# Tail of the edge MLP loop on two blocks at once, partial sums spread over 66 tiles, TensorE two tiles ahead

**Trace summary.** The page is one execution under the profiler, slowest core; times in us unless marked ns, Lnnn a source line. Parts: engine busy times, 40 slices in busy tenths (PEclk is TensorE's granted clock), DMA queues, the critical chain, the costliest instruction groups (busy, mean ns, idle before and its releaser), DMA issues. The chain is left out here.

```text
span 5089.5 us, 107318 instructions
## 1 busy us (share of the span) xinstructions
PE 3682.9 (72%) x21821; PEld 2569.2 (50%) x21821; DVE 3170.9 (62%) x8127; ACT 2502.4 (49%) x6755; POOL 3094.3 (61%) x3284
## 2 busy tenths in 40 slices
PE   4666666666666666649996677877777777777785
PEld 1333333333333333335555566666666666666664
DVE  4777777777777777741113566666666666666666
ACT  4566666666666666631101344444444444454443
POOL 3377777777777777720000577766767667676672
PEclk9755555555555555559997899989999999999998
DMA  9511111111111111136771444434334343343442
GB/s 326 204 52 26 52 52 52 33 46 52 52 52 26 52 52 52 26 137 260 283 288 50 122 116 112 123 105 124 110 109 123 107 124 110 108 123 107 124 112 70
DMA packets 420542, 541.04 MB, mean 106 GB/s; under 512 B 91660, under 2 KB 353548, under 8 KB 407484
## 3 DMA queue, kind: packets, MB, share of 16 engines
q1 hardware_dynamic: 314988, 374.70, 21.9%
q0 software_dynamic: 105168, 162.77, 12.8%
HBM read 438.34 MB, written 98.81 MB: 106 GB/s over the span
## 5 line engine op out<-in xcount | busy, mean ns | idle before, releaser
L1492 POOL DMA_INDIRECT store<-p_table,store x1612 | 1521.1, 944 | 1278.0 <-ACT store L1411 803.4
L676 POOL DMA_INDIRECT store<-rel_table,store x1612 | 1520.9, 943 | 553.4 <-issue 490.9
L700 PE MATMUL ps<-store 128*65 128x128 f32 x3224 | 1052.3, 438 | 485.0 <-DMA store<-rel_table,store 335.2
L700 PEld LDWEIGHTS ps<-store 128*65 128x65 f32 x3224 | 498.8, 213 | 851.8 <-DVE arena L750 594.7
L1543 PE MATMUL ps<-store,ident 128*128 128x128 f32 x3224 | 708.4, 303 | 272.7 <-DVE store L1635 260.2
L1643 DVE TENSOR_TENSOR arena<-arena,ps 128x128 f32 x1612 | 463.0, 287 | 703.4 <-PE ps L1553 506.9
L1423 ACT ACTIVATE store<-ps 128x128 f32<-128x128 f32 x1612 | 448.9, 278 | 755.1 <-PE ps L1546 720.4
L640 ACT CAST arena<-ps 128x392 fp8e4<-128x392 f32 x784 | 800.2, 1021 | 0.0
L750 DVE TENSOR_TENSOR arena<-arena,ps 65x128 f32 x1612 | 451.4, 280 | 539.6 <-PE ps L700 412.4
L638 ACT ACTIVATE arena<-ps,less 128x392 bf16<-128x392 f32 x784 | 460.3, 587 | 632.8 <-PE ps L691 608.8
L1543 PEld LDWEIGHTS ps<-store,ident 128*128 128x128 f32 x3224 | 508.5, 198 | 418.0 <-issue 241.5
(11 more groups left out here) (210 smaller groups left out, 3421.7 us busy)
## 6 DMA issues: line engine op xcount, KB each, us to landing
arena<-counts SPq DMA_DIRECT2D x36, 3136.0 KB, 10.2
arena<-q_table SPq DMA_DIRECT2D x1612, 64.0 KB
rel_table<-arena SPq DMA_DIRECT2D x49, 1024.0 KB, 5.9
counts<-arena SPq DMA_DIRECT2D x12, 3136.0 KB
arena<-counts SPq DMA_DIRECT2D x24, 1536.0 KB
store<-rel_table,store POOLq DMA_INDIRECT x1612
store<-p_table,store POOLq DMA_INDIRECT x1612
arena<-in_xT SPq DMA_DIRECT2D x2, 1568.0 KB, 20.1
```

Source lines behind the costliest of these rows:

```text
L676: pool.indirect_dma_start(feat[:, u, 0:D], None, table, bass.IndirectOffsetOnAxis(ap=stage[:, u:u + 1], axis=0)).then_inc(landed[u], 16)
L700: nc.tensor.matmul(m.ps[0:D + 1, u % 3, 0:P], feat[:, u, :], onehot[:, u, :], start=True, stop=True).then_inc(summed, 1)
L1492: pool.indirect_dma_start(feat[:, u, :], None, p_table, bass.IndirectOffsetOnAxis(ap=stage[:, u:u + 1], axis=0)).then_inc(landed[u], 16)
```

**Starting point.**

| | before |
|---|---|
| time, median of 3 runs | 5092.95 us (5092.88 to 5093.65) |
| profiled execution, its own time | 5093.63 us |
| its span | 5089.5 us |
| TensorE matmul busy | 3682.9 us (72%) |
| VectorE busy | 3170.9 us (62%) |
| GpSimd busy | 3094.3 us (61%) |
| ScalarE busy | 2502.4 us (49%) |
| mean granted TensorE clock | 0.755 |

**Reference program.**

```python
def _L2_gnn_ref(x, edge_index, edge_attr, W1, b1, W2, b2, W_ih, b_ih, W_hh, b_hh):
    ...
    m = jnp.concatenate([x[src], x[dst], edge_attr], axis=-1)
    m = jax.nn.relu(m @ W1.T + b1) @ W2.T + b2
    aggr = jnp.zeros_like(x).at[dst].add(m)
    gi = aggr @ W_ih.T + b_ih
    gh = x @ W_hh.T + b_hh
    ...
    r = jax.nn.sigmoid(i_r + h_r)
    z = jax.nn.sigmoid(i_z + h_z)
    n = jnp.tanh(i_n + r * h_n)
    return (1.0 - z) * n + z * x
...
x = _layernorm(x + _L2_gnn_ref(...), axis=-1)
x = _layernorm(x + _L3_gnn_ref(x, edge_index, L3_gnn_weight, L3_gnn_bias), axis=-1)
```

**Patch.** The GRU and the layer norm now run once for two blocks, in the even iterations, and no longer in every iteration for one block. Their VectorE and ScalarE instructions take both blocks. The layer norm's sums are made by VectorE's reduction and no longer by ScalarE's accumulation, and ScalarE's Square takes what VectorE has subtracted the mean from. The 13 chunks of the partial sums stand at 13 places over the 66 tiles of a pair of iterations, and no longer at every second tile of the odd iteration; the add of a chunk follows two tiles behind its multiplication. The slices of the counts and the block's parts have two buffers, so the loop body takes two pairs (four iterations). TensorE issues the transposes three tiles ahead and the hidden layer two tiles ahead of the sum by destination, before two and one; VectorE's bias and ScalarE's copies and relus move by one tile with it. `act_in` has three buffers, and the sums by destination go round three PSUM banks. The comparison is still made for eleven tiles.

```diff
-TAIL = 24
+TAIL = 27
...
-    slices = take(2 * NB * P // 4)
-    slices_last = take(NB * P // 4)
+    slices = take(2 * 2 * NB * P // 4).rearrange("p (k w) -> p k w", k=2)
+    act_in = take(3 * HID).rearrange("p (k d) -> p k d", k=3)
...
+    bank_of = (0, 1, 7)
...
+    few = THIRD
...
-    def chunk_at(u):
-
-        return [u // 2] if u % 2 == 0 and 0 <= u // 2 < NC else []
+    chunk_places = [0, 5, 10, 15, 20, 25, 30, 35, 40, 47, 51, 55, 60]
+    assert len(chunk_places) == NC and chunk_places[-1] == RING0 + LAST0 - 1
+
+    def chunks_at(v):
+
+        return [c for c in range(NC) if chunk_places[c] == v]
 
     def pairs_of(engine, iteration):
 
-        iteration(0, 0, None)
-        for i in (1, 2):
-            iteration(i, i % 2, 0)
-        with engine.Fori(1, PAIRS - 1) as k:
-            iteration(2 * k + 1, 1, k)
-            iteration(2 * k + 2, 0, k)
-        for i in (last - 1, last):
-            iteration(i, i % 2, PAIRS - 1)
+        def pair(k, buffer):
+            iteration(2 * k + 1, 1, k, buffer)
+            iteration(2 * k + 2, 0, k, buffer)
+
+        iteration(0, 0, None, 0)
+        pair(0, 0)
+        with engine.Fori(0, PAIRS // 2 - 1) as q:
+            pair(2 * q + 1, 1)
+            pair(2 * q + 2, 0)
+        pair(PAIRS - 1, 1)
...
-            def tail(b, u, sub, k):
+            def tail(k, u, buffer, n, all_added):
+                s0 = k * TAIL
                 if u == 10:
-                    wait(act, step, b * TAIL)
+                    wait(act, step, s0)
                     act.nop(nofuse=True)
                     act.activation(x_pair, m.xT_pairs[:, bass.ds(k * P, P)], ACT.Copy).then_inc(step, 1)
-                    act.wait_ge(added, 2 * ET if sub == 2 else ET + RING0 * (b + 1) + LATE)
+                    act.wait_ge(added, all_added)
                     act.nop(nofuse=True)
-                    act.activation(sums, m.acc[:, bass.ds(b * P, P)], ACT.Copy).then_inc(step, 1)
-                if u == 13:
-                    act.wait_ge(step, b * TAIL + 5)
-                    act.activation(gates[:, 0:2 * D], gates[:, 0:2 * D], ACT.Sigmoid).then_inc(step, 1)
-                if u == 15:
-                    act.wait_ge(step, b * TAIL + 8)
-                    act.activation(fresh, fresh, ACT.Tanh).then_inc(step, 1)
...
-                if u == 22:
-                    act.wait_ge(step, b * TAIL + 18)
-                    act.activation(unit, spread_of, ACT.Sqrt).then_inc(step, 1)
...
-            def iteration(i, odd, k):
+                    act.activation(sums[:, 0:n * P], m.acc[:, bass.ds(2 * k * P, n * P)], ACT.Copy).then_inc(step, 1)
+                if u == 14:
+                    act.wait_ge(step, s0 + 6)
+                    act.activation(gates[:, 0:n, 0:2 * D], gates[:, 0:n, 0:2 * D], ACT.Sigmoid).then_inc(step, 1)
+                if u == 16:
+                    act.wait_ge(step, s0 + 9)
+                    act.activation(fresh[:, 0:n, :], fresh[:, 0:n, :], ACT.Tanh).then_inc(step, 1)
+                if u == 21:
+                    act.wait_ge(step, s0 + 17)
+                    act.activation(rest[:, 0:n, :], mixed[:, 0:n, :], ACT.Square).then_inc(step, 1)
+                if u == 23:
+                    act.wait_ge(step, s0 + 20)
+                    act.activation(unit[:, 0:n], squares[:, 0:n], ACT.Sqrt).then_inc(step, 1)
...
+            def iteration(i, odd, k, buffer):
                 n, more = tiles_of(i), not (isinstance(i, int) and i == last)
                 for u in range(n):
+                    if more or u + 3 < n:
+                        turn(i, odd, u + 3)
                     if more or u + 2 < n:
-                        turn(i, odd, u + 2)
-                    if more or u + 1 < n:
-                        relu(i, odd, u + 1)
+                        relu(i, odd, u + 2)
                     if u == 1 and k is not None:
                         restage(i, 2)
                     if more and u in (THIRD + 1, 2 * THIRD + 1):
                         restage(i + 1, u // THIRD - 1)
-                    if k is not None:
-                        tail(i - 1, u, 1 - odd, k)
+                    if k is not None and not odd:
+                        tail(k, u, buffer, 2, ET + RING0 * i + LATE)
...
                     if k is not None and u == 2 and not odd:
-                        wait(sp, t.multiplied, k * NC)
-                        slices_of(k)
+                        if not isinstance(k, int) or k > 1:
+                            sp.wait_ge(t.multiplied, (k - 1) * NC)
+                        slices_of(k, buffer)
 
...
-                nc.tensor.matmul(m.ps[:, 4 + (odd + u) % 2, 0:HID], m.ident[:], act_in[:, (odd + u) % 2, :], start=True, stop=False)
+                nc.tensor.matmul(m.ps[:, 4 + (odd + u) % 2, 0:HID], m.ident[:], act_in[:, u % 3, :], start=True, stop=False)
...
             def total(i, odd, u):
                 g = i * RING0 + u
-                wait(pe, added, g - 1, ET)
+                wait(pe, added, g - 2, ET)
                 pe.wait_ge(activated, g + 1)
-                nc.tensor.matmul(m.ps[:, (odd + u) % 2, 0:P], act_out[:, (odd + u) % 2, :], onehot[:, u, :], start=True,
+                nc.tensor.matmul(m.ps[:, bank_of[u % 3], 0:P], act_out[:, (odd + u) % 2, :], onehot[:, u, :], start=True,
                                  stop=True).then_inc(summed, 1)
 
-            def new_gates_of(b, sub):
-                pe.wait_ge(step, b * TAIL + 2)
-                if isinstance(b, int) and b == 0:
+            def new_gates_of(k, n):
+                pe.wait_ge(step, k * TAIL + 2)
+                if isinstance(k, int) and k == 0:
                     pe.wait_ge(t.weights_made, 5)
-                nc.tensor.matmul(new_gates, sums, sum_gates, start=True, stop=False)
-                own = own_gates if sub != 1 else m.wgru[D:P, :]
-                nc.tensor.matmul(new_gates, x_pair[sub % 2 * D:sub % 2 * D + D, :], own, start=False, stop=True).then_inc(step, 1)
-
-            def partial_of(k, c):
+                else:
+                    pe.wait_ge(t.added, NC * (k - 1) + (10 if n == 2 else 1))
+                for b in range(n):
+                    new = m.ps[:, 6, b * 4 * D:(b + 1) * 4 * D]
+                    nc.tensor.matmul(new, sums[:, b * P:(b + 1) * P], sum_gates, start=True, stop=False)
+                    if b:
+                        pe.wait_ge(t.upper_rows, k + 1)
+                        pe.nop(nofuse=True)
+                    nc.tensor.matmul(new, x_pair[b * D:(b + 1) * D, :], m.wgru[D:P, :] if b else own_gates, start=False, stop=True
+                                     ).then_inc(t.upper_rows if b < n - 1 else step, 1)
+
+            def partial_of(k, c, buffer):
 
                 if c == 0:
-                    pe.wait_ge(step, 2 * k * TAIL)
+                    pe.wait_ge(step, k * TAIL)
                     pe.wait_ge(t.slices_landed, 32 * k)
+                if c == 9:
+                    pe.wait_ge(step, k * TAIL + 5)
                 pe.wait_ge(t.added, NC * (k - 1) + c + 1)
                 pe.nop(nofuse=True)
-                n = blocks_of(c)
+                n, other = blocks_of(c), 1 - buffer
                 for sub in range(2):
-                    p = nc.tensor.matmul(m.ps[:, 6, 0:n * P], parts[:, sub, :], slice_of(c, sub), start=sub == 0, stop=sub == 1)
+                    p = nc.tensor.matmul(m.ps[:, 6, 0:n * P], parts[:, 2 * other + sub, :], slice_of(c, other, sub), start=sub == 0,
+                                         stop=sub == 1)
                 p.then_inc(t.multiplied, 1)
 
-            def iteration(i, odd, k):
+            def iteration(i, odd, k, buffer):
                 n, more = tiles_of(i), not (isinstance(i, int) and i == last)
                 for u in range(n):
+                    if more or u + 3 < n:
+                        turn(i, odd, u + 3)
                     if more or u + 2 < n:
-                        turn(i, odd, u + 2)
-                    if more or u + 1 < n:
-                        hide(i, odd, u + 1)
+                        hide(i, odd, u + 2)
                     total(i, odd, u)
                     if k is not None:
-                        if u == 11:
-                            new_gates_of(i - 1, 1 - odd)
-                        if odd and not (isinstance(k, int) and k == 0):
-                            for c in chunk_at(u):
-                                partial_of(k, c)
+                        if u == 11 and not odd:
+                            new_gates_of(k, 2)
+                        if not (isinstance(k, int) and k == 0):
+                            for c in chunks_at(u if odd else RING0 + u):
+                                partial_of(k, c, buffer)
...
-                wait(dve, hidden, g - 1)
-                dve.scalar_tensor_tensor(act_in[:, (odd + u) % 2, :], wc, m.attr[:, bass.ds(g, 1)],
+                wait(dve, hidden, g - 2)
```

(203 more changed lines are left out.)

4 lines of the change are left out of this document (removed).

**Estimate beforehand.** Consumers set the pace, 90.6 us a pair against the gathers' 81.3; savings of 8 to 9 us, less some remaining waiting, left about 7 us a pair, 172 us over 24.5 pairs: 4920 us, 8 in 10 between 4878 and 4990.

**After the run.** Faster: a run takes 1.2% less time than it did.

The kernel after takes 5035.35 us (median of 4, 5031.99 to 5039.17) beside 5093.12 us before: ratio 0.9883, 95% interval 0.9871 to 0.9895, 57.8 us less. The prediction had 4920 us, and its range ended at 4990 us.

What follows compares the result with a forecast made beforehand.

Steps and rivals of the forecast that it cites:

- the consumers set the pace and the gathers are the floor: Edge MLP loop: TensorE, VectorE and ScalarE take 90.6 us a pair of blocks, against 81.3 us the gathers alone need.
- the room above it: GpSimd's waiting for staged indices in the edge MLP loop: 173.7 us of 1700 us, about 225 us over all 1612 tiles.
- TensorE's wait ahead of the chunks: TensorE's wait for VectorE's partial add before a chunk, 105.2 us over 19 pairs, would go: 5.5 us a pair.
- the whole distance to the floor: Edge MLP loop: 9.3 us a pair above the gathers' floor, of which the change would take 8 to 9 us.
- the tile of lead: TensorE's extra tile of lead would hide some of the delay of relus and copies, about 1 us a pair.
- half the table loads: ScalarE: two of four table loads a pair go, 2 x 1.28 = 2.6 us, of which half counted as exposed.
- the common tail: VectorE's tail on two blocks at once would save perhaps 1.5 us of instructions a pair and half the waits between them.
- The four terms with a figure: Savings a pair from chunk waits, table loads, VectorE's tail and the extra lead; the prediction summed them to 8 to 9 us.
- The other side: If VectorE's program order limits, even-block chunks and tail stop TensorE as much as odd ones free: about 5110 us; slower overall 0.03.

**Why the prediction was wrong.**

The main cause: the 57.8 us came from the loop, which takes 11 passes in place of 22, and the prediction counted nothing for that. With the doubled loop body alone the kernel before took 5038.13 us, beside 5035.35 us with the whole change. What the prediction did count brought, all together, nothing that can be told from zero: it took waits from TensorE and work from ScalarE, while VectorE's program order sets the pace, and VectorE's bias is still only one tile ahead of the hidden layer that needs it. With the bias one more tile ahead the kernel after took 4919.88 us. So the forecast had the direction right by luck. For the kernel before, that VectorE's order sets the pace is read from its rows; a bias further ahead was not tried there.

- **That the consumers set the pace and the gathers are the floor: right.** With the bias further ahead GpSimd's waits for staging fell from 113.9 to 0.6 us in 1700 us of the loop, and the loop ran at the gathers' pace. The floor was sized a little low, 1.23 us a gather: a gather that follows a wait shows no issue gap of 0.30 us of its own, so the average came out short. Measured without waits it is 1.25 us, 82.5 us a pair and not 81.3, and the room above it about 200 us and not 225. The predicted 4920 us is what the kernel takes when the gathers limit throughout; the change got a third of the way.
- **That removing TensorE's wait ahead of the chunks takes 5.5 us off a pair: the step that failed.** The wait did go (105.2 us to none), and the time did not. TensorE was waiting while VectorE did the chunk's add, and VectorE has to do that add of 0.68 us before the next bias wherever the chunk stands. TensorE's wait for the bias rose from 200.6 to 226.3 us. The kernel before with the doubled loop kept 109.6 us of the wait ahead of the chunks and was as fast as the kernel after. With three quarters of each wide add left out of the kernel after, and TensorE's products whole, the time fell by 112.9 us, 4.9 us a pair, where 4.8 us of VectorE's work was cut.
- **What the sum left out: the jump of the loop.** At a jump before, VectorE stood 1.56 us ahead of its bias and 4.60 us ahead of its add, with no engine waited for; between two iterations of one pass it stood 1.28 us, waiting for TensorE. Eleven jumps fewer gave 54.9 us, 5.0 us each. The prediction ascribed the whole distance to the floor, 9.3 us a pair, to waits, table loads and the tail. But in the kernel before with the doubled loop a pair with no jump ahead of it took 84.1 us, where all pairs had taken 90.7: 6.6 us of the distance went with the jump, and only 1.6 us above 82.5 us was left for all the other terms.
- **That the tile of lead hides about 1 us a pair: wrong.** Taking the lead back on all engines gave 5026.89 us, not slower than 5035.35 us. Bias and hidden layer had moved by the same tile. A tile's sum, its add on VectorE, the next bias and the next hidden layer follow each other as before.
- **That half the table loads (1.3 us a pair) and the common tail (1.5 us and half its waits) come off: right in the count, wrong in what they are worth.** The loads fell from 76 to 39 in the stretch, 1.28 us each. The Trainium skill, ScalarE: Activation LUTs, section "What ACT_TABLE_LOAD costs", has the same price for the load itself, about 1283 ns, and the trace agrees; the drain of about 1380 ns that it adds to each switch does not show here, where a load that began at 4159.52 us and took 1.28 us was followed by its activation at 4160.82 us, and the measurement decides. But ScalarE was not the limit: it lost 2502.4 - 2316.4 = 186.0 us of work, VectorE only 3170.9 - 3142.1 = 28.8 us, in part because the layer norm's sums moved from ScalarE to VectorE.
- **The sum itself.** The four terms with a figure come to 5.5 + 1.3 + 1.5 + 1 = 9.3 us, and not to 8 to 9. The 1.5 us and the 1 us were taken from no row.
- **The other side, as the prediction put it:** that VectorE's order is the true limit, and the chunks put into the even iterations cost there what they free in the odd ones. This is what happened: the odd iteration became 9.1 us shorter, of which the doubled loop alone made 2.2 us, and the even one 6.3 us longer. In pairs with no jump ahead the exchange was a loss, 86.2 us a pair beside 84.1 us with the doubled loop alone; in pairs that begin a pass it was a gain, 89.4 us beside 93.0. The price set on this side, 5110 us, lacked the jumps.

Not tried: the spread chunks or the common tail alone, the kernel after with one pair a pass, and a comparison of fewer tiles. What each is worth by itself stays open; together with the lead they came to 2.8 us over the doubled loop, within the spread of the runs.

**What to carry to other kernels.**

When engines hand tiles round in a circle, count for each pair of engines how many tiles the one that provides is ahead of the one that needs it; moving both by a tile changed nothing here, and a wait on one engine is worth only what is left after the other's work in that time. Price a change in the program of the engine that ends the waits last, and test it by cutting that engine's work alone. If a change also alters the loop's body, look at what stands still at the jump, and compare iterations with and without a jump ahead of them: the jump may be the whole gain.

**What the runs showed of the hardware.**

A jump of the loop stopped VectorE and TensorE for several us, as "issue", while GpSimd's gathers went on. Eleven jumps fewer were worth 5.0 us each, on the mean. That is a net figure, since a jump to the start of a longer body costs more: with two pairs a pass and nothing else changed, a pair that begins a pass took 93.0 us and one that does not 84.1 us, where every pair had begun a pass and taken 90.7 us. The longer body also changed which engine was late. With one pair a pass it was VectorE (4.60 us, and TensorE waited for it), with two pairs it was TensorE as well, about once in a pass and with no engine waited for. The kernel before has no such row in its waits; the kernel after, 3200 to 4900 us, has

```profile
PE ps L1544 <- issue: 32.1, 9, 3.8
```

With VectorE's bias one more tile ahead the stop at a jump cost the loop nothing that shows: 82.4 us for a pair that begins a pass and 82.5 us for the other, both at the gathers' pace.

The queues that carry instructions changed too. DMA queues, 3200 to 4900 us, of the kernel before (packets, MB, share of 16 engines):

```profile
q1 hardware_dynamic: 208224, 109.85, 22.7%
q0 software_dynamic: 39630, 81.27, 17.6%
q14 instruction: 225, 1.84, 0.4%
```

and of the kernel after:

```profile
q8 instruction: 115, 1.88, 0.5%
q14 instruction: 229, 1.88, 0.4%
```

Queue 8 carried nothing in this stretch before, and 115 packets of 1.88 MB / 115 = 16.3 KB after; the kernel before with the doubled loop has the same 174 packets in its whole span as the one after, against 49. So this traffic comes with the longer body: one engine's body seems to be fetched again in each pass, about 1.88 MB / 10 passes = 0.19 MB a pass. Queue 14 carried as much before as after, in packets of 8.2 KB. The Trainium skill, Runtime: NRT & Kernel Launch, section "Instruction fetch mechanics", has blocks of 16 KiB, 128 KiB of instruction memory on TensorE, and a stall when a taken branch's target lies outside the current window of two pages. Queue 8 agrees with the block's size, queue 14 does not. If the body before was half of 0.19 MB, it was longer than two such pages and was yet not fetched again; there the measurement decides, and a memory of 128 KiB would hold that half and not the whole. That queue 8 is TensorE's, and that this fetch makes its 3.59 us at the jump, is only argued from these rows.

After TensorE's stop of 3.59 us at a jump of the kernel after, its matmul of 0.39 us took 0.63 us for some 3 us. Its granted clock (PEclk) was 0.50 then, its lower level of 1.2 GHz, and 1.00 in the stop (window and its length in us; busy us and count of PE, PEld, DVE, ACT, POOL; PEclk, DMA share, GB/s):

```profile
4182.30:4185.50 3.20, 0.03 (x1) 0.03 (x1) 1.55 (x2) 0.00 (x0) 2.29 (x4) 1.00 0.36 95
4186.30:4189.30 3.00, 3.00 (x14) 2.46 (x14) 0.42 (x3) 0.55 (x2) 0.00 (x0) 0.50 0.17 44
```
